# Attention with a routed low-rank layer: in the second step of each head pair, the value products moved ahead of the transposes

## What was changed

On TensorE, `transpose` of step s-3 is called after `values` instead of before it. Only in the steps with s % 4 == 1 is there a `values` call, so only there does the order of instructions differ: scores, value products, transposes, where it was scores, transposes, value products. The programs of the other engines are the same.

```diff
             def step(c, s, first=False, last=False, tail=False):
                 if not tail:
                     score(c, s)
-                unit = due(s, LAG_T, 1, first, tail)
-                if unit is not None:
-                    transpose(c, unit)
                 for h in range(2):
                     p = due(s, LAG_PV[h], NBLK, first, tail)
                     if p is not None:
                         values(c, p, h)
+                unit = due(s, LAG_T, 1, first, tail)
+                if unit is not None:
+                    transpose(c, unit)
                 for o in range(NOCT):
                     for quarter in range(4):
```

## The program it belongs to

```python
xn = layernorm(x)
# attention: 16 heads of 64
q = xn @ Wq.T + bq; k = xn @ Wk.T + bk; v = xn @ Wv.T + bv
scores = q @ k.T / 8                       # per head, 512 x 512
scores = where(causal, -inf, scores)
att = softmax(scores) / 8
z = att @ v
attn = concat_heads(z) @ proj
# feed-forward: a dense product, and the one of four low-rank products that a router chooses
ffn = xn @ W.T + gate(xn) * ((xn @ Wd.T) @ Wu.T)
out = x + attn + ffn
```

## Baseline

| what | value |
| --- | --- |
| median of 3 runs | 1411.64 us (1411.59 to 1412.21) |
| the profiled execution | 1412.28 us, span 1410.0 us |
| TensorE matmul busy | 1378.1 us, 98% |
| VectorE busy | 1141.5 us, 81% |
| ScalarE busy | 1029.9 us, 73% |
| GpSimd busy | 966.7 us, 69% |
| value products, matmul (L1082) | 307.7 us |
| transposes of probabilities, matmul (L1058) | 370.5 us |
| mean granted TensorE clock | 0.997 |

### One profiled run, no edit

How to read it: one execution, slowest core, us unless ns; L and a number is a source line. 1 busy time by engine, 2 the same in 40 slices (tenths; PEclk the granted TensorE clock), 3 DMA queues, 4 the chain that set the end, 5 groups by cost and what they waited for, 6 DMA issues and landing times. The chain is left out here.

```text
span 1410.0 us, 34925 instructions
## 1 busy us (share of the span) xinstructions
PE 1378.1 (98%) x11036; PEld 1156.6 (82%) x11036; DVE 1141.5 (81%) x4134; ACT 1029.9 (73%) x3032; POOL 966.7 (69%) x1414
## 2 busy tenths in 40 slices
PE   6999999999999999999999999999999999999997
PEld 4778888788888888888888888888878888788886
DVE  6888878878788887977889788787878878888784
ACT  4777777777777776777777777777777777777774
POOL 5767767666676776767667676775776767677663
PEclk9999999999999999999999999999999999999999
DMA  6544444444454445444444544444444444444441
GB/s 154 117 102 103 116 112 94 110 116 102 106 116 115 94 106 123 95 115 100 113 109 109 121 95 106 113 113 106 103 110 112 98 117 110 113 100 112 106 98 46
DMA packets 113010, 151.91 MB, mean 108 GB/s; under 512 B 18175, under 2 KB 47166, under 8 KB 112830
## 3 DMA queue, kind: packets, MB, share of 16 engines
q1 hardware_dynamic: 112830, 149.68, 45.2%
HBM read 11.20 MB, written 4.19 MB: 11 GB/s over the span
## 5 line engine op out<-in xcount | busy, mean ns | idle before, releaser
L534 POOL TENSOR_TENSOR prob<-prob,rden 128x128 f32<-128x128 f32 (+3 forms) x1024 | 710.0, 720 | 383.4 <-DVE rden L796 381.1
L807 DVE CUSTOM_DVE_ANT_0 prob<-scores,mask 128x128 f32<-128x128 f32 (+3 forms) x1024 | 459.0, 484 | 233.1 <-issue 220.0
L611 ACT ACTIVATE prob<-prob,nmax 128x128 f32<-128x128 f32 (+3 forms) x1024 | 565.4, 556 | 69.1 <-DVE nmax L807 67.4
L1058 PE MATMUL ptp<-ident,prob 128*128 128x128 f32 x2560 | 370.5, 274 | 1.7 <-DVE pt L819 1.0
L622 ACT ACTIVATE pt<-ptp 128x128 f32<-128x128 f32 (+3 forms) x512 | 221.1, 432 | 170.3 <-PE ptp L1058 168.1
L1046 PE MATMUL scores<-k_twice,q_parts 128*128 128x128 f32 (+3 forms) x1024 | 328.4, 331 | 9.8 <-DMA k_twice<-k_hi 5.0
L1049 PE MATMUL scores<-k_low,q_parts 128*128 128x128 f32 (+3 forms) x1024 | 320.6, 323 | 0.0
L1058 PEld LDWEIGHTS ptp<-ident,prob 128*128 128x128 f32 x2560 | 295.4, 140 | 29.4 <-POOL prob L534 4.3
L1082 PE MATMUL zp<-pt,v_sb 128*64 128x64 f32 (+3 forms) x4096 | 307.7, 303 | 0.8 <-DVE z_lo L825 0.8
L1082 PEld LDWEIGHTS zp<-pt,v_sb 128*64 128x64 f32 x4096 | 221.5, 137 | 50.4 <-issue 22.3
L1046 PEld LDWEIGHTS scores<-k_twice,q_parts 128*128 128x128 f32 x1024 | 193.4, 189 | 67.8 <-issue 24.0
(11 more groups left out here) (141 smaller groups left out, 1689.7 us busy)
## 6 DMA issues: line engine op xcount, KB each, us to landing
k_twice<-k_hi SPq DMA_DIRECT2D x512, 128.0 KB, 2.4
q_parts<-q_hi SPq DMA_DIRECT2D x256, 128.0 KB, 2.4
q_parts<-q_lo SPq DMA_DIRECT2D x256, 128.0 KB, 2.4
xin<-in_L_attn_x_dram SPq DMA_DIRECT2D x16, 256.0 KB, 3.6
xres<-in_L_attn_x_dram SPq DMA_DIRECT2D x16, 256.0 KB, 3.1
out_dram<-osb SPq DMA_DIRECT2D x16, 256.0 KB, 2.5
pt<-in_L_attn_Wq_dram SPq DMA_DIRECT2D x1, 512.0 KB, 4.4
pt<-in_L_attn_Wk_dram SPq DMA_DIRECT2D x1, 512.0 KB, 4.8
```

The costliest lines, as they stand in the source:

```text
L534: nc.gpsimd.tensor_tensor(part, part, scale, ALU.mult).then_inc(pn_ready, 1)
L611: nc.scalar.activation(part, part, ACT.Exp, bias=nmax[:, s % NROT, h:h + 1], scale=-1.0, accum_out=den[:, s % NROT, h:h + 1]).then_inc(p_r ...
L807: nc.vector.tensor_tensor_reduce(out=prob[:, s % NROT, h, 0:cols], in0=scores[h][:, 0:cols], in1=mask[:, S - cols:S], scale=-INV_SCALE, sc ...
L1058: done = nc.tensor.transpose(ptp[h][:, P * j:P * j + P], prob[:, s % NROT, h, P * j:P * j + P], ident[:])
```

## Expected

TensorE was taken to bound the kernel, busy almost throughout at full granted clock. 1411.6 + 12 (stalls) - 3 (less waiting for GpSimd) = 1420.6, say 1420 us, range 1401 to 1429.

## Timing with the edit

Change in run time: +1.5%.

| what | value |
| --- | --- |
| median after | 1433.34 us (1431.91 to 1435.83, 4 runs) |
| median before, same series | 1411.93 us (1411.59 to 1412.59, 4 runs) |
| ratio | 1.0151, 95% interval 1.0136 to 1.0165 |
| the profiled execution after | 1435.83 us, span 1433.6 us, mean granted clock 0.998 |

The change costs 21.4 us, 1.5%. The first fence is from the page after the change: busy time by engine, and groups of instructions with busy us, mean ns, and the idle time before them with its releaser.

What follows compares the result with a forecast made beforehand.

Steps and rivals of the forecast that it cites:

- Slower, by this chain: VectorE reaches the scores after the transposes about 0.68 us late, TensorE stalls about 0.3 us; slower by over 0.2%, chance 0.60.
- 12 us of stalls: TensorE waiting at the key job for the bank v_sb empties: 48 to 64 stalls of 0.25 to 0.3 us.
- Three pairs of eight: Three of eight pairs have nothing between transposes and next scores, one only short router products; these pairs stall.
- 3 us less waiting for GpSimd: Transposes coming 2.3 us later no longer wait for GpSimd's probabilities, a part of 4.3 us; 3 credited.
- No change from the edges between kinds of products: The 0.17 us gap before each of 128 value groups, 22.3 us, comes back at the new edges.
- The strongest counter-case: Scores hide the loading of the first value weights: 22.3 us go, new edges cost nothing, kernel ends at about 1400 us.
- The sum: Whole kernel: 1411.6 + 12 for stalls - 3 for less waiting on GpSimd = 1420.6, say 1420 us.

## Afterwards

### Why the prediction was right in its mechanism and wrong in its size

**The cause.** In the second step of each head pair VectorE copies the transposes of a 384-key block out of PSUM and then makes the low part of the projected keys. Before the change it did both while TensorE was at the value products. The change moves the value products ahead of the transposes and so takes this cover away. VectorE then starts on the next scores, with their mask, about 0.7 us late, and TensorE waits for it one and two steps after that. This is shown from both sides. With VectorE's low part of the keys put ahead of the copy, TensorE's order being that of the changed kernel, the time fell from 1433.3 to 1404.95 us. With TensorE's old order and VectorE alone made to wait for the end of the value products, it rose from 1412.6 to 1430.8 us. GpSimd copies the low part of the keys and got it late too (its waits for it rose from 22.3 to 233.8 us), but the trace puts none of TensorE's waits down to that copy.

**Slower, by this chain: right.** The forecast said VectorE would be 0.68 us late where nothing stands on TensorE between the transposes and the next scores. In steps 2, 14 and 18 of a sequence's 32 (counted from 0) the mask starts 0.67, 0.75 and 0.67 us later than before; in steps 6 and 10 it starts no later. That the size fits so well is partly luck. The forecast took 1.32 us after the scores for the new start and 0.64 us for the old one, the latter from step 10, where products with `proj` stand between. In steps 2, 14 and 18 the two were 1.42 to 1.50 and 0.75 us, so both were about 0.1 us low.

**12 us of stalls: this term failed.** The forecast price was 48 to 64 stalls of 0.25 to 0.3 us, called 12 to 16 us (64 of 0.3 us would be 19), and the sum took the lowest, 12. The steps behind the late masks lost 27.9 us; 2.1 us of that stayed when VectorE was on time again. The price per stall came from the slack of the key job, a projection of keys whose PSUM bank VectorE has to empty first: in the one pair that was read, its weights loaded 0.36 us after the bank was emptied. That pair, steps 9 to 12, turned out to be one that loses nothing, because products with `proj` stand between its transposes and its next scores. A stall is VectorE's lateness less the slack that its own pair has, and the median distance between the emptied bank and the key job's weights before was 0.36 us at step 4, 0.17 at step 16 and 0.27 at step 20. A load that waits for the bank follows its emptying by 0.05 us, so the slack proper is 0.05 less: 0.12 and 0.22 us at steps 16 and 20. Lateness less slack is 0.75 - 0.12 = 0.63 and 0.67 - 0.22 = 0.45 us per sequence; steps 15 and 16 lost 0.73 (11.7 / 16) and steps 19 and 20 lost 0.44. At step 4 the same sum gives 0.36, and steps 3 and 4 lost 0.21, so there the rule gives too much and the forecast price was nearer. The forecast also named the key job alone; in step 16 the scores wait as well, 0.25 us, for the row extremes that VectorE forms of step 15. What had eaten the slack of step 16 is shown: with two router operations of VectorE (0.08 and 0.37 us) moved from step 14 to behind the bank, steps 15 and 16 lost 0.45 us less per sequence, and the kernel took 1427.4 us. My first guess, the layernorm statistics, was wrong: moved away, they changed nothing at those steps, and the kernel took 1437.5 us.

**Three pairs of eight: nearly right.** With the old order back in the three second steps that have nothing between transposes and scores, the kernel took 1417.0 us. But I had not counted step 23, 5.8 us, that is 0.36 us per sequence. There TensorE's wait for the bank of a value job rose from 0.13 to 0.49 us. That wait went back to 0.13 us when the low part of the keys was put ahead of the copy, and stayed when only steps 1, 13 and 17 were restored. By the program that job stands in step 21, where it follows the transposes; I had taken work of TensorE in that place for cover. The trace shows two things that the job does not cover. The place had no slack, for TensorE waited for this bank before the change too. And VectorE empties the bank 0.37 us later after the scores of step 23 (2.10 against 1.73): the mask of step 22 starts 0.15 us late, and one of VectorE's router operations behind it (L892) takes 0.43 us, not 0.17 (it took 0.17 again with the low part of the keys ahead). No run moved that operation, and why it takes longer is not shown.

**3 us less waiting for GpSimd: right.** Step 25, where the transposes had waited 0.2 us in each sequence, got 3.0 us shorter.

**No change from the edges between kinds of products: right in the sum, not in how.** The forecast was that the gap in front of the value products, 22.3 us, would go there and come back at the new edges. It neither went nor came back: behind the scores it is 0.135 us, behind the transposes it was 0.168, and the gap of 0.385 us after the value products is the same before and after. The idle time in front of the values' weight loads fell by 4.3 us over all 128 groups, which fits the 4.3 us by which the seven other second steps got shorter. The strongest counter-case, in which the scores hide this gap whole and the kernel ends at 1400 us, failed there: they hide a fifth of it.

**The sum** with the measured terms is 1411.9 + 27.9 (steps behind the late masks) + 2.6 (step 27) - 3.0 - 4.3 - 1.4 (others) = 1433.7, against 1433.3 measured. The terms are from one execution of each kernel, counted from the first score product. The forecast 1420 and its upper bound 1429 were too low by the stall term. In step 27 the transposes wait 0.79 us in 15 sequences and the following job no longer waits for its input. The trace puts the matmuls' wait there down to ScalarE's copy of the block before, not to VectorE, and the step still lost 1.9 us with VectorE on time; no run moved ScalarE's work.

### What to carry to other kernels

When work of the bounding engine is moved, ask what other engines did underneath it, and whether what they do next has any idle time before it: an engine in program order carries its lateness until it meets slack. Read that slack in every place where the pattern occurs, not in one; here it was 0.31, 0.12 and 0.22 us in three places and nothing in a fourth, and small operations worth 0.45 us decided the dearest place. Once the cover has moved, move the covered work with it: the same reordering, with VectorE's two operations exchanged, took 1404.95 us against 1412.6 us before, 0.5 to 0.8% less by the interval. And a gap that vanishes from a list of waits may only have become too short for the list: look at the whole idle time of the line.

### What the runs showed of the hardware

A gap of 0.385 us in the weight loads follows the value products whatever comes next: scores, transposes or a job. In front of the value products the gap is 0.168 us behind transposes and 0.135 us behind score products (medians of the kernel before and of the changed one).

VectorE kept to program order: it idled 1.97 us in front of a copy whose transposes were not done, while the low part of the keys behind it was ready to be made; put ahead, that ran at once. The Trainium skill (TensorE: Matmul & The Clock Gate, section Architectural detail: the array is 16× 32×32, not 1× 128×128) states that VectorE's queue is strictly first in, first out; the traces agree, with 263.4 us of idle time in front of such copies in the changed kernel and 1404.95 us for the kernel in which the two were exchanged.
